# Decaying the states in place in SBUF, with two bank pairs for the exponents and the output projection first in its slot

### What does this kernel compute?

```python
delta = softplus(delta @ W_dt + b_dt)
A = -jnp.exp(A_log)

def step(state, inp):
    x_t, d_t, B_t, C_t = inp
    decay = jnp.exp(d_t[:, :, None] * A)
    state = decay * state + B_t[:, None, :] * x_t[:, :, None]
    y_t = jnp.sum(state * C_t[:, None, :], axis=-1) + x_t * D
    return (state, y_t)
...
y = jnp.swapaxes(ys, 0, 1) * silu(z)
return y @ W_out
```

### Which lines change?

The decay writes its product back into `h` instead of `g_ps`, and the addition takes it from there. Its waits change with that: the decay no longer waits for the additions before it, but for the sums of the state of two slots before (`h_summed`), and the addition drops its wait for those sums. The two banks of `g_ps` become a second `v_ps`, so that the exponents of a pair wait for the exponential two pairs before. `project_out` moves from near the end of TensorE's turn s to its beginning.

```diff
-        v_ps = pb("v_ps", [P, 2, DI])
-        g_ps = pb("g_ps", [P, 2, DI])
+        v_ps = [pb(f"v_ps{k}", [P, 2, DI]) for k in range(2)]
...
-                act.activation(dec[:, p % DEC_RING, :, :], v_ps[:, :, :], ACT.Exp).then_inc(v_taken, 1)
+                act.activation(dec[:, p % DEC_RING, :, :], v_ps[p % 2][:, :, :], ACT.Exp).then_inc(v_taken, 1)
...
             def exponents(p):
                 s, k = divmod(p, 2)
                 pe.wait_ge(rt_loaded[s % RING], 16 * (s // RING + 1))
-                if p:
-                    pe.wait_ge(v_taken, p)
-                else:
+                if p >= 2:
+                    pe.wait_ge(v_taken, p - 1)
+                elif p == 0:
                     pe.wait_ge(w_eff_copied, DT)
                     pe.wait_ge(a_placed, 16 * PARTS)
                     pe.wait_ge(sel_ready, 1)
                 for i in range(2):
-                    last = pe.matmul(v_ps[:, i, :], sel_v[:, :, :].rearrange("p n b -> p (n b)"),
+                    last = pe.matmul(v_ps[k][:, i, :], sel_v[:, :, :].rearrange("p n b -> p (n b)"),
                                      rt[:, s % RING, 2 * k + i, :], start=True, stop=True)
                 last.then_inc(v_ready, 1)
...
             for s in range(FIRST, LAST):
+                n = window_at(s, 15)
+                if n is not None:
+                    project_out(n)
                 if 0 <= s - 2 < SLOTS:
                     sum_state(s - 2)
...
                     project_ffn(n)
-                n = window_at(s, 15)
-                if n is not None:
-                    project_out(n)
...
             def decay(s, k):
                 p = 2 * s + k
                 dve.wait_ge(dec_ready, p + 1)
-                if p:
-                    dve.wait_ge(h_ready, 2 * p)
-                else:
+                pair = h[:, s % HALF, 2 * k:2 * k + 2, :]
+                if s >= HALF:
+                    dve.wait_ge(h_summed, Q * (s - HALF) + 2 * k + 2)
+                elif p == 0:
                     dve.wait_ge(state_cleared, STATES)
-                    dve.wait_ge(w_eff_copied, DT)
-                dve.tensor_tensor(g_ps[:, :, :], dec[:, p % DEC_RING, :, :], h[:, s % HALF, 2 * k:2 * k + 2, :], ALU.mult)\
-                    .then_inc(decayed, 1)
+                dve.tensor_tensor(pair, dec[:, p % DEC_RING, :, :], pair, ALU.mult).then_inc(decayed, 1)
 
             def add_input(s, q):
...
                 if q == 0:
                     dve.wait_ge(xr_loaded[s % RING], 16 * (s // RING + 1))
-                    if s >= HALF:
-                        dve.wait_ge(h_summed, Q * (s - HALF + 1))
...
                 dve.scalar_tensor_tensor(out=h[:, hf, q, :], in0=xr[:, s % RING, q, :],
-                                         scalar=bs[:, n % 2, step, q:q + 1], in1=g_ps[:, q % 2, :],
+                                         scalar=bs[:, n % 2, step, q:q + 1], in1=h[:, hf, q, :],
                                          op0=ALU.mult, op1=ALU.add).then_inc(h_ready, 1)
```

More of the change, by code:

```diff
@@ L559, in _ @@
                         act.wait_ge(w_eff_ready, k + 1)
-                        act.copy(w_eff[:, k, :], (v_ps if k < 2 else g_ps)[:, k % 2, :]).then_inc(w_eff_copied, 1)
+                        act.copy(w_eff[:, k, :], v_ps[k // 2][:, k % 2, :]).then_inc(w_eff_copied, 1)
                     act.wait_ge(w_ffn_turned, 1)
@@ L814, in _ @@
                         for j in range(DT):
-                            last = pe.matmul((v_ps if k < 2 else g_ps)[:, k % 2, :],
+                            last = pe.matmul(v_ps[k // 2][:, k % 2, :],
                                              w_xd_t_sb[:, j, k * P:(k + 1) * P], w_dt_sb[:, j, :],
```

### Where does the old version spend its time?

How to read it: one execution, slowest core, us unless ns; L and a number is a source line. 1 busy time by engine, 2 the same in 40 slices (tenths; PEclk the granted TensorE clock), 3 DMA queues, 4 the chain that set the end, 5 groups by cost and what they waited for, 6 DMA issues and landing times.

```text
span 2100.5 us, 28484 instructions
## 1 busy us (share of the span) xinstructions
PE 1626.7 (77%) x9380; PEld 822.4 (39%) x9380; DVE 1925.2 (92%) x2932; ACT 1505.6 (72%) x1894; POOL 576.1 (27%) x504
## 2 busy tenths in 40 slices
PE   5788778778877877778777878878778877777764
PEld 3433334443443443334443343444333444343322
DVE  4689999999999999999999999999999999999994
ACT  3777777777777777777777777768678777777650
POOL 4222223232323232223232223233123323132211
PEclk9878999899999899989999989989899999999866
DMA  4777667767766766766776776776777776776760
GB/s 124 180 182 188 172 171 189 184 168 190 187 176 179 187 173 175 186 175 177 187 177 171 186 178 172 188 180 180 178 182 181 186 178 171 176 187 176 184 168 15
DMA packets 109074, 365.76 MB, mean 174 GB/s; under 512 B 10011, under 2 KB 60394, under 8 KB 75776
## 3 DMA queue, kind: packets, MB, share of 16 engines
q1 hardware_dynamic: 105856, 361.84, 67.9%
q0 software_dynamic: 3072, 2.10, 0.6%
HBM read 306.88 MB, written 50.33 MB: 170 GB/s over the span
## 4 chain that ended last, share of the span: by engine, by line
DVE 46%; PE 29%; issue 11%; ACT 7%; DMA 4%; POOL 1%; DVEq 0%; SPq 0%; POOLq 0%; ACTq 0%
DVE g_ps L916 18%; DVE h L930 16%; PE pj L749 8%; PE pj L691 7%; DVE xc L875 6%; PE y_ps L632 5%; PE v_ps L607 5%; ACT dec L454 4%; DMA rt<-ln_rows 3%; DVE dl L885 2%; ACT dec L458 1%; DVE st L848 1%; DMA e<-in_emb,ids_sb 1%; DVE v L968 1%; PE pj L715 1%
## 5 line engine op out<-in xcount | busy, mean ns | idle before, releaser
L930 DVE SCALAR_TENSOR_TENSOR h<-xr,bs,g_ps 128x512 f32<-128x512 f32 x1024 | 720.1, 745 | 18.2
L454 ACT ACTIVATE dec<-v_ps 128x1024 f32<-128x1024 f32 x512 | 524.8, 1025 | 244.2 <-PE v_ps L607 244.1
L916 DVE TENSOR_TENSOR g_ps<-dec,h 128x1024 f32<-128x1024 f32 x512 | 659.1, 1287 | 27.0 <-ACT dec L458 5.1
L458 ACT ACTIVATE dec<-dec 128x1024 f32<-128x1024 f32 x512 | 540.3, 1055 | 0.0
L607 PE MATMUL v_ps<-rt,sel_v 72*128 72x512 bf16 x1024 | 341.8, 418 | 221.9 <-ACT dec L454 184.1
L632 PE MATMUL y_ps<-h,cw 128*32 128x512 f32 x2048 | 304.7, 669 | 201.9 <-DVE h L930 201.6
L607 PEld LDWEIGHTS v_ps<-rt,sel_v 72*128 72x128 bf16 x1024 | 65.5, 98 | 591.3 <-issue 488.6
L691 PE MATMUL pj<-w_eff,xc 128*128 128x512 f32 x512 | 240.4, 614 | 0.0
L383 POOL TENSOR_TENSOR dl<-dl,ln_parts 128x512 f32<-128x512 f32 x64 | 87.3, 1364 | 368.9 <-ACT dl L516 368.9
L875 DVE SCALAR_TENSOR_TENSOR xc<-xi,conv_w_sb,xc 128x256 f32<-128x256 f32 x384 | 187.0, 556 | 0.0
L376 POOL TENSOR_TENSOR ve<-mv,ln_eps 128x2 f32<-128x2 f32 x32 | 33.7, 1055 | 534.1 <-DVE mv L851 534.1
(11 more groups left out here) (101 smaller groups left out, 1939.1 us busy)
## 6 DMA issues: line engine op xcount, KB each, us to landing
xr<-x_rows SPq DMA_DIRECT2D x256, 1024.0 KB, 7.2
ln_rows<-ln_parts SPq DMA_DIRECT2D x64, 384.0 KB, 8.7
rt<-ln_rows SPq DMA_DIRECT2D x256, 96.0 KB
x_rows<-xr_sb SPq DMA_DIRECT2D x64, 256.0 KB, 7.4
xi<-xi SPq DMA_DIRECT2D x31, 384.0 KB, 9.4
out<-e SPq DMA_DIRECT2D x64, 128.0 KB
w_in_sb<-in_w_in SPq DMA_DIRECT2D x1, 1024.0 KB
xr<-in_w_xd_t SPq DMA_DIRECT2D x1, 1024.0 KB, 7.4
```

The source lines that it names most:

```text
L454: act.activation(dec[:, p % DEC_RING, :, :], v_ps[:, :, :], ACT.Exp).then_inc(v_taken, 1)
L458: act.activation(dec[:, p % DEC_RING, :, :], dec[:, p % DEC_RING, :, :], ACT.Exp, scale=-1.0)\
L916: dve.tensor_tensor(g_ps[:, :, :], dec[:, p % DEC_RING, :, :], h[:, s % HALF, 2 * k:2 * k + 2, :], ALU.mult)\
L930: dve.scalar_tensor_tensor(out=h[:, hf, q, :], in0=xr[:, s % RING, q, :], scalar=bs[:, n % 2, step, q:q + 1], in1=g_ps[:, q % 2, :], op0=A ...
```

### How long did it take before?

| | before |
|---|---|
| median of 3 runs | 2106.74 us (2103.13 to 2111.23) |
| profiled execution, its own time | 2102.31 us |
| its span | 2100.5 us |
| VectorE busy | 1925.2 us (92%) |
| TensorE busy | 1626.7 us (77%) |
| ScalarE busy | 1505.6 us (72%) |
| GpSimd busy | 576.1 us (27%) |
| decay, line 916 | 659.1 us, 512 of 1287 ns |
| input addition, line 930 | 720.1 us, 1024 of 745 ns |
| convolution taps, line 875 | 187.0 us, 384 of 556 ns |
| first exponential, line 454 | 524.8 us; idle before it 244.2 us, for TensorE |
| VectorE before the decay, for an exponential | 5.1 us, once |
| VectorE before the gate, for the state sum | 13.4 us in 33 waits |
| chain that ended last | VectorE 46%, TensorE 29%, issue 11%, ScalarE 7% |

### What was expected?

The prediction took VectorE, busy 92% of the span, to bound the kernel: 2107 us, less 35 for the decay's wait and 30 for the projection, plus 90 for contention, gives 2132 us. Range 2078 to 2175 us.

### What happened to the run time?

New time over old: 1.0111, so slower.

The changed kernel takes 2130.20 us, the median of 6 runs (2126.36 to 2133.68), against 2107.45 us of the kernel before beside it on the same chip (6 runs). The ratio is 1.0111, with a 95% interval of 1.009 to 1.0133: slower by 1.1%, or 23 us. The profiled execution took 2128.18 us, its span is 2126.4 us.

A forecast was written before the change was run, and what follows sets the result against it.

The forecast's parts named there:

- VectorE as the bound: Whole kernel: VectorE, busy 92% of the span, sets the time; the decay and two additions are most of that.
- The size of the contention: VectorE instructions with two SBUF tensors, stretched beside GpSimd: 90 us added, taken between estimates of 51 and 112 us.
- the upper bound: GpSimd's split and block scaling: each of eight instructions a window holds up the one behind it, 3.5 us a window, 112 us.
- The wait of the decay for the additions in front: On VectorE, a decay directly behind an addition loses 0.18 us at 192 decays; removing the wait saves 35 us.
- The projection put first: At the start of TensorE's slot: removes most of the residual addition's 36.9 us wait for it, saving 30 us.
- The second pair of banks: Exponents' PSUM banks: close to nothing gained by itself, since VectorE waits for an exponential only once, 5.1 us.
- The sum: Whole kernel's time: decay wait and projection savings taken off, contention added, 2107 - 35 - 30 + 90 = 2132 us.

### Why was the prediction right?

**The main cause.** The changed kernel is 1.1% slower because its 1024 input additions take both tensors from SBUF and are then held up by GpSimd's instructions. They took 817.3 us in place of 720.1 with a median that hardly moved (746 to 751 ns) and a maximum that went from 750 to 1643 ns. With GpSimd's large instructions cut to 8 columns the same additions took 749 ns in the mean and never over 764, and the change, on top of a kernel before with the same cut, made it 65 us faster (1995.31 against 2060.24 us) instead of 23 us slower. The prediction put this hold-up above what the other parts gain, and so forecast slower; that holds.

**VectorE as the bound.** The prediction took every microsecond on VectorE for one of the end. That holds in the main, not microsecond for microsecond. VectorE was 92% busy and is now 95%; busy time rose by 90.2 us, idle time fell by 64.3, and the span grew by 26 us. With only the decay put in place, busy time rose by 89.5 us and the kernel by 72; with GpSimd cut in the kernel before, busy time fell by 63.2 us and the kernel by 44. The rest became waits or came out of them.

**The size of the contention.** Forecast were 90 us between two bounds: 51 us if the stretch stayed in proportion to busy time, 112 if each GpSimd instruction of the split and the scaling held up the VectorE instruction behind it. The stretch of additions, decays and convolution taps grew by 97 + 5 + 6 = 108 us; measured against the two kernels with GpSimd cut, it is 173 us after and 62 before, 111 more. So the upper bound was nearly met, and 90 was too low. The reason is visible in the slot where GpSimd scales the blocks and then splits ln(delta). Its four instructions used to run beside additions that read only one tensor from SBUF (1.41 us a pair, with or without GpSimd). Now there is no such instruction between two decays, and the two pairs take 2.98 and 2.18 us. It is one place and not all: of the 93 us by which the 126 held-up additions exceed 750 ns each, 89 fall in this slot of the windows and the one before it, while the second split of a window met convolution taps and a decay, which read two tensors from SBUF already before.

The Trainium skill's page "SBUF — State Buffer", section "Who interferes with whom", says that a VectorE instruction with two SBUF inputs contends with a GpSimd instruction that reads SBUF, that one with at most one such input, outside certain fast modes, does not, and that the port pair they share is an exclusive lock, where the order of issue decides who blocks. This case's traces agree: the additions with one SBUF input lay between 739 and 750 ns over the whole kernel, and a decay begun 0.12 us into a GpSimd instruction of 1.21 us ran 0.95 us over its median of 1.23, close to the 1.09 us that the GpSimd instruction had left.

**The wait of the decay for the additions in front.** The prediction put it at 192 times 0.18 us, 35 us. Its size on VectorE is right: decays that began 0.10 us behind the additions now begin 0.08 us before their end, and the idle time before the decays fell from 27.0 to 5.6 us. But with the wait put back alone the kernel took only some 23 us more (2152.91 against 2130.20, on two occasions; 25 by the ratios, give or take 10). At places where GpSimd holds up the decay anyway the wait hides behind it (1.46 us for such a decay with the wait, 1.62 without), 5.6 us in all, and some 6 us of other waits went.

**The projection put first.** Forecast 30 us; moved alone it gave 31 us (2104.57 to 2073.78), the residual addition's wait for it falling from 36.9 to 3.6 us. Moved alone it also lengthened the gate's wait for the sum of the state, from 13.4 to 28.1 us, which the forecast did not say.

**The second pair of banks.** This step was wrong. The prediction gave it close to nothing, because VectorE waited for an exponential only once. But the banks do not act only there: TensorE runs its program in order, and with one pair its exponents wait for ScalarE while a projection and the sum of the state stand behind them. With one pair in the changed kernel the gate waited 24.8 us for that sum instead of 5.0, and the kernel took 2152.50 us, 22 more. The wait to look at was TensorE's on the exponential (184.1 us before, 4.0 after), and then what stood behind it.

**The sum.** 2107 - 35 - 30 + 90 = 2132 us lies 2 us from the measured 2130, partly by luck: contention was 18 us larger than taken, the decay's wait some 12 us smaller, and the banks' 22 us were missing on the other side. Nor do the sizes simply add: 2107 - 23 - 31 + 108 - 22 is 2139. Measured one upon the other, the decay in place with its wait gone costs 72 us, the projection first then takes off 24 (2176.14 to 2152.50) and the second pair 22, which leaves 26 of slowdown, where 23 were measured.

### What carries over to other kernels?

Before moving an operand from PSUM to SBUF, look at which instructions of VectorE never vary in duration while GpSimd works: GpSimd ran beside those without holding them up, and here an addition of 746 ns that gained a second SBUF input became one of up to 1643. Go through GpSimd's instructions one by one and ask what each will find beside it; shares of busy time gave half of what was measured. The hold-up is less than GpSimd's own time: 173 us here, for 372 us of the five GpSimd instructions in question. A wait that a second buffer removes is to be followed along the queue of the engine that waits, since the work that stands behind it may be what the critical engine needs. And where a change bundles parts, time them alone: here the move of the projection by itself gives 1.4%, the whole bundle loses 1.1%.

### What did the runs show of the hardware?

- The hold-up works both ways. Cut to 8 columns, GpSimd's last instruction of the split had a median of 201 ns in the kernel whose additions take one tensor from PSUM, and 592 ns in the one where they take both from SBUF; the longest took 1462 ns in both.

```profile
L388 POOL TENSOR_TENSOR ln_parts<-dl,ln_parts x64: 201/592/1462, 55.6 to 1881.8; 128x8 bf16<-128x8 f32 x64
```

```profile
L389 POOL TENSOR_TENSOR ln_parts<-dl,ln_parts x64: 199/201/1462, 53.2 to 1953.4; 128x8 bf16<-128x8 f32 x64
```

  The first line is of the changed kernel with the cut, the second of the kernel before with it.
- With GpSimd out of the way, a scalar-tensor-tensor instruction in float32 ran as fast with both tensors in SBUF as with one in PSUM: a median of 750 against 746 ns for 512 elements. The Trainium skill's page "Vector Engine (DVE) Microarchitecture Reference", section "Points that are easy to get wrong", says that two SBUF sources other than bf16 halve its throughput; the measurement here differs, and it decides.
- A decay that waits for the addition directly in front of it began 0.10 us after the addition's end, at 202 of 204 places; without that wait it began 0.08 to 0.09 us before the end, at all 204. The semaphore cost 0.18 us each time.
- With one pair of banks, TensorE's granted clock fell from 1.00 to 0.50 behind waits of 1.94 and 1.21 us, and a projection that took 3.60 us at other places took 6.16.
- With the decay in place alone, TensorE's mean granted clock was 0.837, against 0.894 in the kernel before and 0.884 in the changed one. What lowered it was not followed up.
